# Column maxima ahead of the last gain, and another order of statistics and weight operations before a group norm

### What does this kernel compute?

```python
def kernel_reference(x, Wq, bq, Wk, bk, Wv, bv, weight_matrix):   # x: (1, 256, 96, 96)
    # layer 0
    g = group_norm(x, 32)
    q = floor(255 * (abs(g) - min) / (max - min))      # per channel
    FQ = abs(ifft2(fft2(q) * small_low_frequency_mask))
    Query = conv1x1(FQ, Wq, bq)
    Q_mask = max(Query.reshape(96, 256 * 96), axis=0)  # the column maxima
    mask = (ones @ Q_mask).reshape(1, 256, 96, 96)     # softmax over an axis of one is 1
    Value = conv1x1(g, Wv, bv)
    x1 = x + Value + Value * mask
    # layer 1
    return x1 + conv3x3(group_norm(x1, 32), weight_matrix)
```

### What does the change do?

The last triple's column maxima are reduced ahead of the gain of the triple before it, on VectorE. The early aggregate covers 20 chunks and not 21, and the statistics of chunk member (6, 2), whose x comes by the last accumulating transfer, stand between the last triple's second and third. On GpSimd that transfer is issued behind the weight operations of its step, and the last two weight operations stand behind the x additions and the sum of the first rows. VectorE waits for the weights ahead of its first conversion for the convolution.

```diff
--- before.py
+++ after.py
@@ -77,6 +77,7 @@
 F16_BASE = 1024.0
 ROUND = 2.0 ** 23 + 0x6400
 SLOTS = 2 * MODS
+EARLY = RCH - MEMBERS - 1
 WSTEPS = TRIPLES * MEMBERS // (3 * HALVES)
 LOWEST = -3.0e38
 LOADS = 6
@@ -249,8 +250,8 @@
         sums_x = fb("sums_x", [P, 3, len(ACT_LOADS)])
         mv = fb("mv", [P, HALVES, 2])
         gn_t = fb("gn_t", [P, 8, HALVES])
-        early = stats[:, :, RCH - MEMBERS - 1, 3:6]
-        early_n = float((RCH - MEMBERS) * RC)
+        early = stats[:, :, EARLY - 1, 3:6]
+        early_n = float(EARLY * RC)
         first_bias = fb("first_bias", [P, HALVES])
         pre = fb("pre", [P, 2, TR, HALVES * W])
         ext = fb("ext", [P, 2, LOADS])
@@ -476,12 +477,9 @@
                     if tables:
                         pool.wait_ge(s_field, 3 * i + j + 1)
                         table(i + 1, j)
-                    final = i == TRIPLES - 1 and j == MEMBERS - 1
-                    if before and final:
-                        residual(i - 1, j)
                     if units:
                         weights((MEMBERS * i + j) // WSTEPS, (MEMBERS * i + j) % WSTEPS)
-                    if before and not final:
+                    if before:
                         residual(i - 1, j)
                     if i == TRIPLES - 1 and j < 2:
                         first_rows(j, (2, 0)[j])
@@ -509,8 +507,6 @@
             for i in range(1, TRIPLES - 1):
                 triple(i)
             triple(TRIPLES - 1, tables=False)
-            weight_lo(NK - 1, 4)
-            weight_lo(NK - 1, 5)
             for j in range(MEMBERS):
                 pool.wait_ge(s_xlast[j], 16)
                 pool.wait_ge(s_gain, 3 * (TRIPLES - 1) + j + 1)
@@ -519,6 +515,8 @@
             pool.wait_ge(s_pre, 2)
             pool.wait_ge(s_pre_scaled, 1)
             pool.tensor_tensor(pre[:, 0], pre[:, 0], pre[:, 1], ALU.add).then_inc(s_pre, 1)
+            weight_lo(NK - 1, 4)
+            weight_lo(NK - 1, 5)
 
             pool.wait_ge(s_mT, RCH)
             pool.wait_ge(s_wlo, POS * NK)
@@ -1135,9 +1133,11 @@
                         power(i + 1 if final else i, 0 if final else j + 1)
                     if query:
                         query_max(i, j)
+                    if last and final:
+                        columns(i)
                     if before:
                         gain(i - 1, j)
-                    if query and final:
+                    if query and final and not last:
                         columns(i)
                     if before and final:
                         x1_stats(i - 1, 0)
@@ -1154,20 +1154,20 @@
             for j in range(MEMBERS):
                 gain(TRIPLES - 1, j, last_mask_ps[j])
             x1_stats(TRIPLES - 2, 1)
-            x1_stats(TRIPLES - 2, 2)
-
-            dve.wait_ge(s_stat2, 2 * (RCH - MEMBERS))
+            dve.wait_ge(s_stat2, 2 * EARLY)
             for a in range(HALVES):
-                ins = dve.bn_aggr(mv[:, a, :], stats[:, a, 0:RCH - MEMBERS].rearrange("p c s -> p (c s)"))
+                ins = dve.bn_aggr(mv[:, a, :], stats[:, a, 0:EARLY].rearrange("p c s -> p (c s)"))
             ins.then_inc(s_agg, 1)
             dve.wait_ge(s_agg, 1)
             mark(dve.memset(early[:, :, 0], early_n))
-            for j in range(MEMBERS):
-                x1_stats(TRIPLES - 1, j, last=True)
+            x1_stats(TRIPLES - 1, 0, last=True)
+            x1_stats(TRIPLES - 1, 1, last=True)
+            x1_stats(TRIPLES - 2, 2)
+            x1_stats(TRIPLES - 1, 2, last=True)
             dve.wait_ge(s_early, 2)
             dve.wait_ge(dve_step, steps[0])
             dve.wait_ge(s_stat2, 2 * RCH)
-            group_norm(1, 2, 0, 2, 2 * MEMBERS + 1, 2 * (RCH - MEMBERS) - 1)
+            group_norm(1, 2, 0, 2, 2 * (RCH - EARLY) + 1, 2 * EARLY - 1)
 
             def transform(c, p):
                 d = [xc[:, j:j + WT * (TR - 1) + 1:WT].rearrange("p t k w -> p t (k w)") for j in range(6)]
@@ -1266,6 +1266,7 @@
             src = value[:, 1, 0:(XR - 1) * W]
             dve.wait_ge(s_norm, 3)
             dve.wait_ge(s_pre, 3)
+            dve.wait_ge(s_wlo, POS * NK)
             dve.wait_ge(s_bias6, 1)
             for k in range(HALVES):
                 half = slice(k * W, (k + 1) * W)
```

### What did one profiled run look like?

How to read it: one execution, slowest core, us unless ns; L and a number is a source line. 1 busy time by engine, 2 the same in 40 slices (tenths; PEclk the granted TensorE clock), 3 DMA queues, 4 the chain that set the end, 5 groups by cost and what they waited for, 6 DMA issues and landing times.

```text
span 471.1 us, 6475 instructions
## 1 busy us (share of the span) xinstructions
PE 427.4 (91%) x2222; PEld 365.7 (78%) x2222; DVE 372.8 (79%) x613; ACT 218.0 (46%) x306; POOL 115.0 (24%) x148
## 2 busy tenths in 40 slices
PE   0299999998999999993399999999999999999997
PEld 0154444775778777772399999999999999999997
DVE  5879997973679999998799967885894986786653
ACT  1445777956789888873225115114311411520210
POOL 1126200004398898899200000000000000000000
PEclk9999999999999999997589999999999999999999
DMA  8960300134268887986000030020003003003004
GB/s 332 414 266 0 75 1 1 42 94 117 52 119 174 152 157 159 176 159 133 1 1 0 1 134 2 2 122 11 0 0 134 0 0 134 0 0 134 0 0 134
DMA packets 16279, 40.44 MB, mean 86 GB/s; under 512 B 2435, under 2 KB 10246, under 8 KB 16134
## 3 DMA queue, kind: packets, MB, share of 16 engines
q0 software_dynamic: 8400, 15.34, 16.9%
q1 hardware_dynamic: 7862, 24.89, 13.8%
HBM read 30.79 MB, written 9.44 MB: 85 GB/s over the span
## 4 chain that ended last, share of the span: by engine, by line
PE 68%; DVE 10%; ACT 10%; issue 4%; DMA 4%; POOL 1%; SPq 1%; DVEq 1%; ACTq 0%; POOLq 0%
PE psum L931 48%; PE psum L780 10%; DVE scratch L1094 4%; ACT scratch L604 3%; DMA xn<-x 3%; ACT scratch L598 2%; PE psum L757 2%; ACT psum L595 2%; PE psum L904 2%; PE psum L745 2%; PE psum L765 2%; DVE stats L1128 2%; DMA table_ring<-inverse 1%; DVE column_max L1112 1%; ACT u_w L607 1%
## 5 line engine op out<-in xcount | busy, mean ns | idle before, releaser
L931 PE MATMUL psum<-v_ring,u_w 128*128 128x384 f32 x1260 | 226.5, 342 | 0.0
L931 PEld LDWEIGHTS psum<-v_ring,u_w 128*128 128x128 f32 x1260 | 226.3, 188 | 0.0
L696 ACT ACTIVATE v_ring<-v_buf 128x768 fp32r<-128x768 f32 x35 | 29.6, 847 | 103.0 <-PE psum L931 95.3
L857 PE MATMUL psum<-wq_sb,scratch 128*128 128x256 f32 x288 | 72.7, 383 | 0.4 <-ACT scratch L604 0.4
L857 PEld LDWEIGHTS psum<-wq_sb,scratch 128*128 128x128 f32 x288 | 49.5, 190 | 12.7 <-ACT scratch L604 1.3
L1206 DVE TENSOR_TENSOR v_ring<-v_buf,v_ring 128x768 fp32r<-128x768 f32 x35 | 33.4, 955 | 21.2 <-ACT v_ring L696 21.2
L780 PE MATMUL psum<-xn,scratch 128*128 128x512 f32 x104 | 48.0, 622 | 2.1 <-DVE scratch L981 2.1
L780 PEld LDWEIGHTS psum<-xn,scratch 128*128 128x128 f32 x104 | 20.5, 199 | 27.6 <-issue 25.0
L1014 DVE TENSOR_REDUCE ext<-scratch 128x1 f32<-128x1536 f32 x24 | 40.1, 1743 | 0.0
L703 ACT ACTIVATE odd_b<-psum 128x384 f32<-128x384 f32 x24 | 11.8, 492 | 59.3 <-PE psum L931 59.3
L1094 DVE TENSOR_TENSOR scratch<-scratch,psum 128x768 f32<-128x768 f32 x24 | 22.8, 951 | 17.4 <-ACT scratch L598 12.8
(11 more groups left out here) (124 smaller groups left out, 581.9 us busy)
## 6 DMA issues: line engine op xcount, KB each, us to landing
xn<-x SPq DMA_DIRECT2D x12, 768.0 KB, 12.0
value<-x POOLq DMA_DIRECT2D x21, 384.0 KB, 5.5
out<-value SPq DMA_DIRECT2D x5, 1536.0 KB, 5.2
table_ring<-inverse POOLq DMA_DIRECT2D x24, 288.0 KB, 5.5
region_w<-wconv SPq DMA_DIRECT2D x6, 384.0 KB, 3.2
region_w<-forward SPq DMA_DIRECT2D x1, 1728.0 KB, 19.7
scratch<-x SPq DMA_DIRECT2D x3, 384.0 KB, 4.8
out<-value SPq DMA_DIRECT2D x2, 576.0 KB, 3.5
```

The costliest lines, as they stand in the source:

```text
L696: act.activation(split_part(p, 0), transformed(p), ACT.Copy).then_inc(s_hi, 1)
L857: pe.matmul(query_ps[:, d], fq[:, j, a, d * P:(d + 1) * P], wq_sb[:, a, :], start=a == 0, stop=False)
L931: last = pe.matmul(product(p, m).rearrange("p t w -> p (t w)"), u_w[:, n, p, wl, m * P:(m + 1) * P], v_ring[:, p % VS, vl, :, n // 3, n % ...
```

### How long did it take before?

| | us |
|---|---|
| median of 3 runs | 473.32 (472.6 to 474.1) |
| profiled execution, its own time | 472.89 |
| its span | 471.1 |
| PE (TensorE) busy | 427.4 (91%) |
| DVE (VectorE) busy | 372.8 (79%) |
| ACT (ScalarE) busy | 218.0 (46%) |
| POOL (GpSimd) busy | 115.0 (24%) |

### Faster or slower?

Change in run time: -0.33%.

The kernel after took 471.49 us (median of 7 runs, 471.07 to 471.92) against 473.15 us (7 runs, 472.43 to 474.1) for the kernel before: a ratio of 0.9967, with a 95% interval of 0.9956 to 0.9979. That is 1.66 us less by the medians, and 1.0 to 2.1 us by the interval. The profiled execution after took 471.49 us, with a span of 469.7 us.

A forecast was written before the change was run, and what follows sets the result against it. VectorE was taken to bound the stretch from last query maximum to first convolution product, TensorE the convolution after it. The likely 0.55 us from closing VectorE's holes, reaching the end nearly whole, gave 472.8 us, range 471.7 to 474.0.

The forecast's parts named there:

- The hole that closes: VectorE ahead of the last gains: column maxima 0.67 us earlier close one hole, nearly the other; likely 0.55, at most 0.88 us.
- the rest only makes room: Other moves take no work off VectorE; aggregates trade loss and gain; GpSimd's additions start some 0.5 us earlier.
- The late transfer as the danger: Transfer landing 2.5 us later than any seen, or later clock return, gives about 474.9 us; slower by over 0.3%: 0.07.
- The clock: the step that failed: TensorE's clock rise: if it follows the products' start, all 0.55 us count; if it keeps its time, about half.

### Why was the prediction wrong: right on VectorE's waits, wrong on the clock?

It said 472.8 us with a range of 471.7 to 474.0, likeliest within 0.3% of the kernel before; the time was 471.49 us. The direction was right. The gain was put at 0.55 us and measured 1.66 us, and 1.13 us when the two kernels were timed again.

**Main cause of the outcome.** VectorE's two waits for the last mask transposes, 0.70 and 0.18 us, shrank to one of 0.17 us, and no new wait took their place, so the first convolution product came 18.36 us after the start of the last query maximum instead of 19.08. That is 0.72 us (18.38 us and 0.70 us in a second profile of the kernel after). With the TensorE clock held full by extra products in the idle gap, so that the fall and rise of the clock have no part in it, the two kernels took 470.85 and 470.20 us: the order of the work gives 0.65 us. The rest of the 1.66 us went with TensorE's clock, 0.61 us on average when the kernels were timed again, and with scatter between the two comparisons.

**The hole that closes.** The prediction gave 0.55 us of at most 0.88: one hole closed and the other nearly, with VectorE reaching the first gain of the last triple 0.35 us earlier. The gap shrank by 0.72 us. The way it works was right and the term a little too small, but one part of it was overlooked: the holes depend on the clock as well. The maxima started 0.74 us earlier (0.46 us after the start of the query maximum instead of 1.20), yet the first gain only 0.39 us earlier, because in this profile TensorE fell to half clock at 215.74 us, just as the transposes began: nine of them took 2.46 us in one go, where in the kernel with the maxima first alone, still at full clock, the first three took 0.55 us and VectorE did not wait at all. With the clock held full, the kernel before has the hole of 0.70 us and not that of 0.18 us, and the kernel after has none.

**That the rest only makes room.** Right, and more binding than the prediction said. The maxima first, alone: 472.45 us beside 472.29 us for the kernel before, since VectorE waited 0.96 us for the transfer of x. Everything but the maxima: 472.14 us beside the same 472.29 us, with a hole of 0.71 us still there. Everything but GpSimd's reordering: 472.78 us beside 472.46 us, with 0.93 us of waits for the x additions. All three parts together are worth something, and no tested subset is; that the late place of the statistics is needed too was estimated from the transfer's landing (some 1.7 us of wait without it) and not run. GpSimd's additions are a chain of their own: their record of three is 5.35 us long in the kernel after. By the Trainium skill, page GPSIMD Engine Reference, section Performance versus the Vector engine, an addition of 2048 f32 elements takes 4497 ns; for 768 elements that is an estimate of 1.7 us each. The trace agrees: between the starts of the first addition and of the operation behind the third lie 223.00 - 217.71 = 5.29 us, 1.76 us each.

**The late transfer as the danger.** It did not come. The prediction had the transfer issued at 216.4 us and there by 223.4; it was issued at 215.80 us and landed 6.1 us later, at 221.9 (the slowest of six such transfers took 7.1 us), and the statistics that need it ran without a wait. The 474.9 us that the prediction set on this or a late clock were not worked out there, and no run here tests them.

**The clock: the step that failed.** The prediction said that if the clock's rise follows the start of the products all 0.55 us count, and if it keeps its time about half; so it gave the clock no gain of its own. The runs show neither case. In the six profiles of kernels without extra products (before, after twice, and the three with a part of the change taken out), read from windows of 1 us, the rise came 20.48 us behind the fall each time, and the fall came anywhere from 2.4 to 4.5 us after the start of the last query maximum. The time from the first product to the end grew with the delay of the rise (to 0.1 us, as the spans are given): rise after 4.53 us, 238.2 us to the end; 4.80, 238.3; 4.95, 238.4; 5.56, 238.6; 5.78, 238.7; 5.85, 238.7. At full clock throughout it was 237.3 us. So a cost of 0.9 to 1.4 us by half clock is in every one of these executions, and it varies with the place of the rise: 0.32 us of the gain between the first two profiles is that.

The larger part shows in the runs whose mean clock was higher. When the two kernels were timed again, five of the eight runs of the kernel after had a mean granted clock of 0.982 and averaged 470.86 us; the other three (0.977 or 0.978) averaged 471.84 us, and the 18 runs of the kernel before (none at 0.982) 472.51 us. So 0.67 us come without a better clock, and the better clock goes with 0.98 us more in 5 of 8 runs, 0.61 us on average; together 1.28 us. In the kernel with everything but the maxima, three runs at 0.982 averaged 471.59 us and the other seven 472.51 us, about the same step. Over all runs whose clock is listed, 0.982 came in 9 of 15 of the kernel after and in 2 of 37 of the kernel before. Sorted by the time from the last query maximum to the first convolution product in each kernel's profile: 19.28 us, 0 of 10; 19.21 us, 0 of 11; 19.08 us, 2 of 37; 18.94 us, 3 of 10; 18.4 us, 9 of 15. The better clock was more frequent where that gap was shorter.

The Trainium skill, page TensorE: Matmul & The Clock Gate, section Part 1: The HAM clock gate, says that the monitor's window is free-running and does not start anew with a kernel, so that the point of the transition depends on where in it the first product lands. The traces agree: the rise came anywhere from 4.53 to 5.85 us after the first product, in kernels that do the same work there.

**What stays open.** The first comparison gave 1.66 us, the second 1.13 us by medians, 1.28 us by means, and their intervals overlap (1.0 to 2.1 and 0.8 to 1.8). By the second ratio, 0.9973, the kernel after would have stood at 472.0 us beside the 473.32 us from which the prediction started, inside its range; so how far it missed is partly chance, and that it left out the clock is not. The clocks of the runs of the kernel before in the first comparison are not listed, and there the runs after at 0.982 were only 0.39 us under the others; that part of the 1.66 us was not traced further than to scatter between the comparisons. None of the profiled executions had 0.982, so whether its low stretch begins later or ends earlier was not seen. Its length can be estimated: a mean of 0.982 over some 469 us, with half clock as the low level, is 16.4 to 17.4 us of half clock in place of 20.48 us. Why a shorter gap meets it more often was not tested.

### What carries over to other kernels?

When several waits stand close behind each other on one engine, closing the first only moves the wait: list what each later step needs, and at what time, and move all of it in one change; a part tried alone may show nothing and is still needed. The gap on TensorE cost here its own length and then a stretch at half clock, 0.9 to 1.4 us behind the first product. Count both, list the granted clock of every run, and expect a small cut of such a gap to pay more or less than its length, depending on the run. To measure an ordering change without the clock's part, fill the gap in both versions with a few idle products and compare those, and see in the timeline that the fill delays nothing: with 53 products the kernel before took 3.0 us longer, with 44 better placed ones 1.6 us less.

### What did the runs show of the hardware that was not expected?

- The low stretch lasted 20.48 us in each profile without extra products, though it began at places that differed by 1.84 us in the kernels before and after (217.58 and 215.74 us) and by up to 3.0 us over all six (218.72 us with GpSimd's order put back).
- In the gap itself half clock cost time too: with extra products, the time from the last query maximum to the first convolution product fell from 19.08 to 18.75 us in the kernel before and from 18.36 to 17.80 us in the kernel after. Transposes in threes took 0.55 us at full clock, and nine took 2.46 us in one go at half.
- Extra products that keep the clock at 1.00 made the kernel before 1.6 us faster (470.85 against 472.46 us), as much as the change itself in its first comparison, and with the change together 2.3 us (470.20 us).
- Half clock for 4.5 to 5.9 us behind the first product cost 0.9 to 1.4 us, less than a third of that time, in part because VectorE holds TensorE up there at full clock (0.88 us of wait).
- One product of 256 columns from plain f32 tiles took two records of 0.22 us at full clock (60 records in 13.12 us for 30 products), and one of as many columns from tiles kept as f32r one record of 0.13 us (21 in 2.76 us).
